# Attention values as two float16 parts under a scale per head, in place of three bfloat16 parts

### What does this kernel compute?

```python
# x, ctx_2048: (4, 1024, 1024) float32; 16 heads of 64 channels
x = _layernorm(x + _L0_attn_ref(x, W_in, b_in, W_out, b_out))   # linear attention: K, V, rope, sum over tokens, then Q
x = _layernorm(x + _L0_xattn_ref(x, ctx_2048, ctx_2048))        # the attention that the change touches
x = _layernorm(x + _L0_ffn_ref(x, U, V, W1, b1, W2, b2))

# _L0_xattn_ref, per batch and head; q from x, k and v the same rows of ctx_2048
scores = einsum('bhqd,bhkd->bhqk', q, k) * 64 ** -0.5
scores = where(key > query, -inf, scores)                       # causal
out = einsum('bhqk,bhkd->bhqd', softmax(scores), v)
```

### What was edited?

The values are scaled by 2^14 / (largest magnitude of the head) and split in two float16 parts instead of three bfloat16 parts. The largest magnitude of each channel is found by VectorE in the keys' rows of the same context (keys and values are the same tensor); it is written to device memory, read back as one row in all partitions, and reduced per head. VectorE then makes the scale and keeps its inverse for the normalisation; ScalarE makes the high parts with the scale, VectorE the low parts, and GpSimd has no work on the values any more. The low weights are multiplied with the first part only, the high weights with both.

```diff
--- before.py
+++ after.py
@@ -43,10 +43,11 @@
 NORM_FLOOR = 1e-12
 ROPE_THETA = 10000.0
 MASKED = -1e30
-PARTS = 3
+PARTS = 2
 VG = DH + 1
 VCOLS = PARTS * VG
-VLESS = 2 * VG
+TOP_LOG2 = 14
+TOP_FLOOR = 1e-28
 
 
...
@@ -212,14 +216,25 @@
                 def begin(t, kind):
                     sp.wait_ge(ck_lo_ready, t * 2 + 1)
                     sp.dma_start(ck_raw, ctx_t[bass.ds(t * P, P), :]).then_inc(ck_loaded, 16)
-                    sp.wait_ge(cv_low_ready, t + 1)
+                    sp.wait_ge(cv_low_ready, t * 2 + 1)
                     sp.dma_start(cv_raw.rearrange("p (e n) -> p e n", e=2),
                                  ctx_v[bass.ds(t * 2 * P, 2 * P), :].rearrange("(e p) n -> p e n", p=P)
                                  ).then_inc(cv_loaded, 16)
                     store_rows(t * 2, k_hi_d, k_lo_d, t)
+                    store_channel_top(t)
                     sp.wait_ge(ck_lo_ready, t * 2 + 2)
                     raw = ck_raw.rearrange("p (c r) -> p c r", c=2) if kind == "v" else ck_raw
                     sp.dma_start(raw, weight_rows(kind, t)).then_inc(ck_loaded, 16)
+                    load_tops(t)
+
+                def store_channel_top(t):
+                    sp.wait_ge(channel_ready, t + 1)
+                    sp.dma_start(tops_d[bass.ds(t * P, 1), 0:P].rearrange("o p -> p o"), channel_top[:, :]
+                                 ).then_inc(channel_stored, 16)
+
+                def load_tops(t):
+                    sp.wait_ge(channel_stored, 16 * t + 32)
+                    sp.dma_start(tops[:, :], tops_d[bass.ds(t * P, 1), 0:P].to_broadcast([P, P])).then_inc(tops_loaded, 16)
...
                 def end(t):
                     store_rows(t * 2 + 1, w_hi_d, w_lo_d, t)
-                    sp.wait_ge(cv_low_ready, t + 2)
+                    sp.wait_ge(cv_low_ready, t * 2 + 3)
                     sp.dma_start(v_parts_d[bass.ds(t * 2 * P, 2 * P), :].rearrange("(e p) n -> p e n", p=P),
                                  cv_parts[:, :, :].rearrange("p (e t) v -> p e (t v)", e=2)).then_inc(cv_stored, 16)
...
                 def values(t):
                     act.wait_ge(cv_loaded, 16 * t + 16)
                     act.wait_ge(cv_stored, 16 * t + 16)
-                    act.activation(cv_parts[:, :, 0:DH], cv_raw.rearrange("p (t d) -> p t d", d=DH),
-                                   ACT.Copy).then_inc(cv_top_ready, 1)
-                    act.wait_ge(cv_rest_ready, t + 1)
-                    act.activation(cv_parts[:, :, VG:VG + DH], cv_raw.rearrange("p (t d) -> p t d", d=DH),
-                                   ACT.Copy).then_inc(cv_mid_ready, 1)
+                    act.wait_ge(scale_ready, t + 1)
+                    for e in range(2):
+                        act.activation(cv_parts[:, e * TPB:(e + 1) * TPB, 0:DH],
+                                       cv_raw[:, e * BANK:(e + 1) * BANK].rearrange("p (t d) -> p t d", d=DH),
+                                       ACT.Copy, scale=head_scale[:, e:e + 1]).then_inc(cv_hi_ready, 1)
 
                 def context(t):
                     rows(t * 2)
+                    rows(t * 2 + 1)
                     values(t)
-                    rows(t * 2 + 1)
...
-                def values(t):
-                    rest = cv_raw.rearrange("p (t d) -> p t d", d=DH)
-                    pool.wait_ge(cv_top_ready, t + 1)
-                    pool.tensor_tensor(rest, rest, cv_parts[:, :, 0:DH], ALU.subtract).then_inc(cv_rest_ready, 1)
-                    pool.wait_ge(cv_rest_ready, t + 1)
-                    pool.wait_ge(cv_mid_ready, t + 1)
-                    pool.tensor_tensor(cv_parts[:, :, 2 * VG:2 * VG + DH], rest, cv_parts[:, :, VG:VG + DH],
-                                       ALU.subtract).then_inc(cv_low_ready, 1)
-
                 def context(t):
                     rows(t * 2)
-                    values(t)
...
+                def channel_tops(t):
+                    dve.wait_ge(ck_loaded, 16 * (t * 2) + 16)
+                    dve.wait_ge(channel_stored, 16 * t + 16)
+                    dve.tensor_reduce(channel_top[:, :], ck_raw, AX_X, ALU.max,
+                                      apply_absolute_value=True).then_inc(channel_ready, 1)
+
+                def scales(t):
+
+                    dve.wait_ge(tops_loaded, 16 * t + 16)
+                    dve.wait_ge(unit_ready, t * 2)
+                    dve.tensor_reduce(head_tops[:, :], tops[:, :].rearrange("p (e d) -> p e d", e=2), AX_X,
+                                      ALU.max).then_inc(head_ready, 1)
+                    dve.wait_ge(head_ready, t + 1)
+                    dve.tensor_scalar(head_tops[:, :], head_tops[:, :], TOP_FLOOR, 2.0 ** -TOP_LOG2,
+                                      ALU.max, ALU.mult).then_inc(unit_ready, 1)
+                    dve.wait_ge(unit_ready, t * 2 + 1)
+                    dve.wait_ge(cv_low_ready, t * 2 + 1)
+                    dve.reciprocal(head_scale[:, :], head_tops[:, :]).then_inc(scale_ready, 1)
+                    dve.tensor_copy(unit_all[:, bass.ds(t * 2, 2)], head_tops[:, :]).then_inc(unit_ready, 1)
+
+                def values_lo(t):
+                    for e in range(2):
+                        at = slice(e * TPB, (e + 1) * TPB)
+                        dve.wait_ge(cv_hi_ready, t * 2 + e + 1)
+                        dve.scalar_tensor_tensor(out=cv_parts[:, at, VG:VG + DH],
+                                                 in0=cv_raw[:, e * BANK:(e + 1) * BANK].rearrange("p (t d) -> p t d", d=DH),
+                                                 scalar=head_scale[:, e:e + 1], in1=cv_parts[:, at, 0:DH],
+                                                 op0=ALU.mult, op1=ALU.subtract).then_inc(cv_low_ready, 1)
+
                 def tile(t, pair, u, batch=None):
                     first = batch is not None and u == 0
                     even, odd = k_rows[:, 0:HALF], k_rows[:, HALF:ROT]
                     cos, sin = cs[:, u, 0, :], cs[:, u, 1, :]
+                    channel_tops(t)
                     dve.wait_ge(acc_ready, t)
                     dve.wait_ge(k_ready, t + 1)
                     dve.tensor_tensor(k_rows[:, :], ps_k[:, :], bias[:, 0:D], ALU.add).then_inc(k_read, 1)
+                    scales(t)
                     dve.wait_ge(k_read, t + 1)
                     dve.wait_ge(cs_loaded[u], 16 * pair + 16)
                     dve.tensor_tensor(rot[:, 0, :], even, cos, ALU.mult).then_inc(chain, 1)
@@ -648,6 +684,7 @@
                     dve.wait_ge(rot_read, t + 2)
                     dve.tensor_tensor(even, rot[:, 0, :], rot[:, 1, :], ALU.subtract).then_inc(chain, 1)
                     dve.tensor_tensor(odd, rot[:, 2, :], rot[:, 3, :], ALU.add).then_inc(roped, 1)
+                    values_lo(t)
...
-                        pe.matmul(o_tile(i, VLESS), w_lo[:, p, at:at + P], v_parts[:, u, j, 0:VLESS],
+                        pe.matmul(o_tile(i, VG), w_lo[:, p, at:at + P], v_parts[:, u, j, 0:VG],
                                   start=opens, stop=False, skip_group_check=True)
                         mm = pe.matmul(o_tile(i, VCOLS), w_hi[:, p, at:at + P], v_parts[:, u, j, :],
                                        start=False, stop=j == min(i, TPB // 2), skip_group_check=True)
...
-                    dve.tensor_tensor(o_sum[:, u, :, :], o_raw[:, :, 0:DH], inverse.to_broadcast([P, TPB, DH]),
-                                      ALU.mult).then_inc(o_final, 1)
+                    dve.scalar_tensor_tensor(out=o_sum[:, u, :, :], in0=o_raw[:, :, 0:DH],
+                                             scalar=unit_all[:, bass.ds(n, 1)],
+                                             in1=inverse.to_broadcast([P, TPB, DH]), op0=ALU.mult, op1=ALU.mult
+                                             ).then_inc(o_final, 1)
```

More of the change, by code:

```diff
@@ L93, in rsqrt, with stage_front @@
     return pool.tensor_tensor(mv[:, 3:4], mv[:, 2:3], minus_half[:, :], ALU.pow)
-def stage_front(nc, sems, a_all, ident, x, x_t, w_in_t, b_in, rope_rows, ctx_t, ctx_v, w_out_t, b_q, b_out, rope_cols,
-                w1, v_t, u_t, k_hi_d, k_lo_d, w_hi_d, w_lo_d, v_parts_d, x1, x1_hi_t, x1_lo_t):
+def stage_front(nc, sems, a_all, unit_all, ident, x, x_t, w_in_t, b_in, rope_rows, ctx_t, ctx_v, w_out_t, b_q, b_out, rope_cols,
+                w1, v_t, u_t, k_hi_d, k_lo_d, w_hi_d, w_lo_d, v_parts_d, tops_d, x1, x1_hi_t, x1_lo_t):
     with ExitStack() as stage:
@@ L115, in stage_front @@
         ones = shared.sb("kv_ones", [P, 1])
+        channel_top, tops = shared.sb("kv_channel_top", [P, 1]), shared.sb("kv_tops", [P, P])
+        head_tops, head_scale = shared.sb("kv_head_tops", [P, 2]), shared.sb("kv_head_scale", [P, 2])
         with ExitStack() as early:
@@ L130, in stage_front @@
             junk = c.sb("kv_junk", [P, D], BF16)
-            cv_parts = c.sb("kv_cv_parts", [P, 2 * TPB, VCOLS], BF16)
+            cv_parts = c.sb("kv_cv_parts", [P, 2 * TPB, VCOLS], F16)
             ps_k = c.ps("kv_ps_k", [P, D])
@@ L167, in stage_front @@
```

(23 more changed lines are left out.)

### Where does the old version spend its time?

The page is one execution under the profiler, slowest core; times in us unless marked ns, Lnnn a source line. Parts: engine busy times, 40 slices in busy tenths (PEclk is TensorE's granted clock), DMA queues, the critical chain, the costliest instruction groups (busy, mean ns, idle before and its releaser), DMA issues. The chain is left out here.

```text
span 3258.8 us, 56816 instructions
## 1 busy us (share of the span) xinstructions
PE 3111.4 (95%) x18944; PEld 2570.3 (79%) x18944; DVE 2010.9 (62%) x3788; ACT 1094.2 (34%) x1697; POOL 1408.8 (43%) x700
## 2 busy tenths in 40 slices
PE   5999999997999999999699999999997999999997
PEld 4888888886898899887477777777776888888886
DVE  4555655553344344434577777777755888888887
ACT  3332222221222222221377777777761000000000
POOL 2655555552223222322377777777762222222221
PEclk9999999998999999999799999999998999999998
DMA  5776656668334333433666666666675211112120
GB/s 198 261 256 234 237 215 242 236 226 329 101 126 135 116 116 129 135 103 103 154 166 165 170 169 169 169 170 169 166 227 210 72 65 71 64 64 71 58 73 36
DMA packets 271110, 503.12 MB, mean 154 GB/s; under 512 B 85072, under 2 KB 151248, under 8 KB 270800
## 3 DMA queue, kind: packets, MB, share of 16 engines
q1 hardware_dynamic: 194704, 433.72, 42.9%
q10 hardware_dynamic: 71744, 51.92, 4.9%
q0 software_dynamic: 4608, 16.78, 1.3%
HBM read 325.53 MB, written 176.55 MB: 154 GB/s over the span
## 5 line engine op out<-in xcount | busy, mean ns | idle before, releaser
L968 POOL TENSOR_TENSOR at_w_lo<-at_w_full,at_w_hi 128x1152 f16<-128x1152 f32 x256 | 610.8, 2386 | 280.6 <-ACT at_w_hi L953 279.0
L949 ACT ACTIVATE at_w_full<-at_ps_s 128x512 f32<-128x512 f32 (+3 forms) x768 | 364.9, 486 | 248.5 <-PE at_ps_s L1028 165.8
L1050 PE MATMUL at_ps_o<-at_v_parts,at_w_hi 128*128 128x195 bf16 x2304 | 409.3, 248 | 0.0
L1048 PE MATMUL at_ps_o<-at_v_parts,at_w_lo 128*128 128x130 bf16 x2304 | 391.2, 223 | 1.4 <-POOL at_w_lo L968 1.4
L998 PE MATMUL at_ps_m<-at_k_twice,at_q_split 128*128 128x512 f32 (+2 forms) x768 | 332.4, 435 | 36.4 <-DMA at_k_twice<-k_hi_d 22.3
L1096 DVE CUSTOM_DVE_ANT_0 at_masked<-at_ps_m,at_mask_q 128x384 bf16<-128x384 f32 (+3 forms) x512 | 267.6, 523 | 130.6 <-PE at_ps_m L998 93.7
L1443 DVE SCALAR_TENSOR_TENSOR ff_vx<-ff_h_x,ff_w 128x1024 bf16<-128x1024 f32 x256 | 315.3, 1232 | 4.5
L953 ACT ACTIVATE at_w_hi<-at_w_full 128x1152 f16<-128x1152 f32 x256 | 298.1, 1164 | 8.1
L70 PE MATMUL pr_ps_q<-pr_xt_hi,fr_w_hi 128*128 128x256 f32 x960 | 272.6, 284 | 12.6 <-POOL pr_xt_lo L475 10.1
L1021 PE MATMUL at_ps_s<-at_q_shift,at_k_rest 128*128 128x512 f32 (+2 forms) x768 | 264.9, 345 | 5.9 <-DMA at_k_rest<-k_lo_d 5.9
L71 PE MATMUL pr_ps_q<-pr_xt_lo,fr_w_hi 128*128 128x256 f32 x960 | 270.1, 281 | 0.0
(11 more groups left out here) (158 smaller groups left out, 7625.2 us busy)
## 6 DMA issues: line engine op xcount, KB each, us to landing
fr_xt_raw<-in_x_t SPq DMA_DIRECT2D x64, 512.0 KB, 5.2
at_k_twice<-k_hi_d SPq DMA_DIRECT2D x128, 256.0 KB, 5.5
v_parts_d<-kv_cv_parts SPq DMA_DIRECT2D x32, 780.0 KB, 6.6
at_v_parts<-v_parts_d SPq DMA_DIRECT2D x64, 390.0 KB, 3.3
kv_w_raw<-in_ctx_t SPq DMA_DIRECT2D x32, 512.0 KB, 6.7
kv_w_raw<-in_ctx_v SPq DMA_DIRECT2D x32, 512.0 KB, 6.9
k_hi_d<-kv_ck_hi SPq DMA_DIRECT2D x32, 512.0 KB, 2.6
k_lo_d<-kv_ck_lo SPq DMA_DIRECT2D x32, 512.0 KB, 3.0
```

The source lines that it names most:

```text
L949: act.activation(w_full[:, p, at + start:at + last], ps_s[slot % 2][:, start - first:last - first], ACT.Exp, scale=DH ** -0.5).then_inc(w_ ...
L968: pool.tensor_tensor(w_lo[:, p, :], w_full[:, p, :], w_hi[:, p, :], ALU.subtract).then_inc(w_lo_ready, 1)
L1048: pe.matmul(o_tile(i, VLESS), w_lo[:, p, at:at + P], v_parts[:, u, j, 0:VLESS], start=opens, stop=False, skip_group_check=True)
L1050: mm = pe.matmul(o_tile(i, VCOLS), w_hi[:, p, at:at + P], v_parts[:, u, j, :], start=False, stop=j == min(i, TPB // 2), skip_group_check=True)
```

### How fast was the old version?

| quantity | before |
| --- | --- |
| time, median of 3 runs | 3256.39 us (3255.75 to 3265.4) |
| time of the profiled execution | 3260.53 us |
| its span | 3258.8 us |
| TensorE (PE) busy | 3111.4 us, 95% |
| VectorE (DVE) busy | 2010.9 us, 62% |
| GpSimd (POOL) busy | 1408.8 us, 43% |
| ScalarE (ACT) busy | 1094.2 us, 34% |
| matmuls with the high weights (L1050) | 2304, busy 409.3 us |
| matmuls with the low weights (L1048) | 2304, busy 391.2 us |
| store of the value parts (L233) | 32, 780 KB each, 6.6 us to landing |

### What did the forecast say?

The prediction took TensorE to bound the attention stage. From 3256 us it took 85 us of gain there and added 15 us of loss in the K and V part: 3186 us, range 3135 to 3250 us.

### Did it help?

The edit cost 6.8% of the run time.

The kernel got slower: 3483.47 us, the median of 4 runs (3481.26 to 3485.74), against 3260.77 us of the kernel before beside it. The ratio is 1.0683, with a 95% interval of 1.066 to 1.0706. The span of the profiled execution went from 3258.8 to 3480.0 us, by 221.2 us.

| stretch of the span | before | after | difference |
| --- | --- | --- | --- |
| to the last V matmul of the K and V part | 762.2 | 1002.8 | +240.6 |
| from there to the last sum over tokens | 41.3 | 59.7 | +18.4 |
| attention, first to last value matmul | 1601.3 to 2455.6 | 1863.8 to 2672.4 | -45.7 |

A forecast was written before the change was run, and what follows sets the result against it.

The forecast's parts named there:

- TensorE bounds the attention stage before: Attention stage: TensorE is the bound, busy 592 of 600 us, with ScalarE, VectorE and GpSimd busy 430 to 450.
- short moving sides make a pair of value matmuls cheaper: Attention stage: 195 moving columns instead of 325 cut a pair from 0.14 to about 0.10 us, gaining some 95 us.
- the stage would give 85 us: Attention stage: some 95 us from cheaper value matmuls, less about 8 us lost at its end, should give 85 us.
- 8 us were lost to DMA at the stage's end: Attention stage's end: DMA is 96% busy with the next stage's weights, so shorter heads bring nothing; about 8 us lost.
- the change closes a loop through device memory in the K and V part: K and V part: tops' store, read back, scale, rotation and low parts must finish before the same queue stores the values.
- The size of that loop: K and V part: 22 to 25 us against the tile's 22.2, with 5 to 6 us for tops' store and read back.
- 15 us were booked for the whole part: K and V part: 15 us of loss, as some 10 us of TensorE slack, available once, hides most of the loop.
- The strongest way to the other side: K and V part: loop of 26 us or more paces 32 tiles, kernel about 3285 us; chance of slower 0.10.

### Why was the prediction wrong?

The kernel got slower because of one small transfer. The change writes 128 single floats, one from each partition, side by side into 512 bytes of device memory, once a tile. That store took 9.2 us to landing, and while it was on its way the loads behind it in the queue were held up (the 512 KB load behind it took 9.8 us in place of 4.1 to 4.4). With the same 128 floats written 4096 bytes apart, in the same place and with the same waits, the store took 3.0 us and the kernel 3268.95 us (one execution) instead of 3483.47: 214.5 us, nearly all of the loss. The row of tops was read from another place in that kernel and landed in 3.7 us instead of 5.2, so up to 48 us of the 214.5 may belong to the read back; the store's own 6.2 us over 32 tiles make 198 us.

Point by point:

- That TensorE bounds the attention stage before, and that short moving sides make a pair of value matmuls cheaper: right. Forecast were 0.10 us a pair against 0.14, put at 95 us over 2304 pairs (0.04 us a pair make 92). By the mean distances between starts the low matmul went from 59 to 30 ns and the high one, where another pair follows it, from 85 to 58 ns. With 2304 and 1536 of these in the stage that is 106 us.
- That the stage would give 85 us: wrong. It gave 46 us (854.3 to 808.6 us). The step that failed took an engine's busy share, 72% of the time for VectorE, as proof that nothing waits for it. The distances from one start to the next, averaged over the stage's middle and multiplied by their number in the stage, show where the rest went. From the last value matmul of a group to the maxima matmul behind it they grew from 84 to 142 ns, from the maxima matmul to the first score matmul from 266 to 281 ns, from there to the second from 184 to 190 ns; with 768 of each this is 61 us lost of the 106. There TensorE waits once a head for VectorE's normalisation and once for a maximum: 13.9 and 13.0 us recorded in 500 us of the changed kernel, against 6.2 us for the maxima before and nothing listed for the normalisation. The idle time that the trace records is less than what is lost, 49.1 us in 740 (6.6%) against 12.75 in 770 (1.7%), or some 40 us over the stage, because a short matmul is recorded with 0.22 us where the next may start 0.06 us after it. The size of VectorE's sums isn't the cause: with each cut from 0.42 to 0.16 us the kernel stayed at 3225.53 us against 3225.68. What sets these waits stays open. No run tests whether 8 us were lost to DMA at the stage's end, as forecast; the middle's distances alone come to the measured 46 us (an estimate), which leaves little room for it.
- That the change closes a loop through device memory in the K and V part: right. The tops go out, come back, and set the scale, and the values' low parts let the queue go on. It is now this loop that paces the part, at 29.5 us a tile instead of 22.2 (means over the part: 30.0 and 21.9).
- The size of that loop: wrong, and this step decides the outcome. The store of the tops and their read back were forecast at 5 to 6 us for both, from the 3.0 and 4.1 us of 512 KB transfers in the same queue. They took 10.2 and 4.5 us in the tile shown (medians 9.2 and 5.2), some 9 us more. The loop was forecast at 22 to 25 us, of which most was to be hidden in TensorE's slack, and 15 us were booked for the whole part. At 29.5 us the loop is 7.3 us a tile longer than the old period, nothing hides that, and the part became 241 us longer up to its last V matmul. With the floats apart, store and read back take 3.1 and 3.9 us, the loop 23 to 24 us, and the part is 30 us longer than before: still twice what was booked.
- The strongest way to the other side was named as this loop, at 26 us a tile and 3285 us, with a chance of 0.10. It came, and worse: 29.5 us a tile and 3483 us. Two things were missing: that a small store can take longer than a large one, and that it holds up what stands behind it. The second shows with the row of tops read from a place where it lay ready, so that nothing waited for the store: the kernel still took 3346.22 us and the tile 25.0 us, because the weight rows behind the store came late and the values are split after them.

So the bill reads: the two float16 parts with no reduction and no store of the tops (the row read from where it lay ready), -35 us (3225.68 us against 3260.72, a ratio of 0.9893 with an interval of 0.9877 to 0.991); the reduction, the store with its floats apart and the wait for it, +43 us (3268.95, one execution); the floats side by side and the read back from where they were written, +214.5 us (3483.47). Even with a fast store, then, the change would have brought nothing: 3268.95 us against 3260.72.

### What carries over to other kernels?

When a change sends a value through device memory and an in-order queue waits for it, write down the whole loop, each transfer with its own landing time, and compare the sum with the period of the work; price a transfer by one of the same form, since a row of 512 KB says nothing of 128 single floats. Be wary of writing a column of single elements side by side into one short stretch of memory: here that cost 6.2 us a store against 32 or 4096 bytes apart. Spreading them leaves a row that has to be read back from spread places, and gathering them on chip first is another way; neither was tried here. An engine at 72% busy may still be what a faster neighbour waits for; look for the waits that come once a round, and ask which of its instructions they wait for before making another one lighter.

### What did the runs show of the hardware?

A store of 128 four-byte packets landed in 9.2 us when they lay side by side, in 3.2 us at 32 bytes apart and in 3.0 us at 4096 bytes apart; 128 packets of 512 bytes in different rows took 2.9 us. So for these stores the closeness of the four-byte writes costs, and between four and 512 bytes in different rows the size does not. The cost does not show in the records of the packets: side by side, 32 and 4096 bytes apart alike, the store's 128 packets start within 1.7 to 1.9 us of the issue and are recorded with 9 ns each. It lies between there and the landing. The 4096-byte packets around the store, most of them recorded with 0.16 us each, then show it: in the tile at 518.8 us of the changed kernel some of those behind it are recorded with up to 5.9 us.

The Trainium skill, page "DMA: Bandwidth & Descriptors", section "Why small descriptors are slow (HBM only)", states a fixed overhead a packet for small descriptors. It can't explain the 9.2 us, since the same number of packets, with the same overhead, landed in 3.0 us when they lay apart. The Trainium skill, same page, section "Specifications", says that below 512 bytes the engine does a read-modify-write. By itself that isn't the cost either, since four-byte writes that lie apart are below 512 bytes too and landed in 3.0 us. Such steps on the same piece of memory, one after the other, would fit the 9.2 us, but no run here shows the mechanism. The Trainium skill, same page, section "Rules for kernel authors", says that a strided or non-contiguous last dimension becomes one descriptor per element. The trace agrees for the floats 4096 bytes apart: packets under 512 bytes rose from 85072 to 90192, by 160 a tile. Side by side, where the destination is contiguous, they rose by as many. Of the 160, 128 are the store's, and the other 32 come with the two added transfers: with the read back alone there were 85584, 16 a tile more than before.

The granted clock fell where TensorE waited once a tile. These are busy times of the stretch from 300 to 700 us, first of the changed kernel and then of the one with the floats 4096 bytes apart.

```profile
300.00:700.00 400.00, 333.86 (x1317) 265.29 (x1318) 167.62 (x242) 73.27 (x92) 105.43 (x55) 0.89 0.63 173
```

```profile
300.00:700.00 400.00, 388.15 (x1672) 311.12 (x1671) 225.17 (x308) 94.51 (x119) 131.81 (x69) 1.00 0.62 215
```

With waits of up to 6.7 us before V in this stretch, the mean clock was 0.89 of full speed; with waits of at most 1.5 us it was 1.00 (2.4 GHz throughout). With the row lying ready and the slow store kept the waits were up to 5.1 us and the clock 0.95. In the changed kernel no engine waited for the matmuls of K or V, so the slower matmuls filled time in which TensorE would have waited: a consequence of the loop, and no term of the sum.
